# Two normalised products on eight cores: identity from VectorE, one three-bank unit per job, another placement

**Profile.** The page is one execution under the profiler, slowest core; times in us unless marked ns, Lnnn a source line. Parts: engine busy times, 40 slices in busy tenths (PEclk is TensorE's granted clock), DMA queues, the critical chain, the costliest instruction groups (busy, mean ns, idle before and its releaser), DMA issues.

```text
span 136.0 us, 2162 instructions; the slowest of 8 cores (133.1 to 136.0 us)
## 1 busy us (share of the span) xinstructions
PE 106.4 (78%) x584; PEld 64.9 (48%) x584; DVE 96.1 (71%) x243; ACT 74.6 (55%) x198; POOL 70.4 (52%) x149
## 2 busy tenths in 40 slices
PE   5930069943999799999999999999999999975000
PEld 4710066721446254666556565675474567642000
DVE  1064001146877499989999999999999999899600
ACT  3040004503848999989999898937357863520000
POOL 5000000051900769669449793998796995893000
PEclk9998556998559999999999999999999999999955
DMA  3999999999400026464762539836799998999993
GB/s 92 225 281 277 338 328 328 317 351 329 182 5 2 2 58 115 173 116 116 209 152 108 107 71 203 322 65 122 235 184 203 323 339 160 276 211 255 403 386 147
DMA packets 6987, 27.60 MB, mean 203 GB/s; under 512 B 832, under 2 KB 832, under 8 KB 6976
## 3 DMA queue, kind: packets, MB, share of 16 engines
q1 hardware_dynamic: 5040, 19.79, 41.5%
q0 software_dynamic: 1936, 7.68, 29.8%
HBM read 10.36 MB, written 9.44 MB: 146 GB/s over the span
## 4 chain that ended last, share of the span: by engine, by line
PE 47%; issue 24%; DVE 14%; POOL 7%; ACT 1%; DVEq 0%; POOLq 0%
PE z_ps L462 32%; PE rows_ps L446 9%; POOL s_wide L384 7%; DVE z_ps L569 5%; PE z_ps L469 4%; DVE y_sb L569 3%; DVE x_sb L577 2%; PE stat_ps L435 1%; ACT s_rows L352 1%; DVE beta L550 1%; DVE inv_var L522 0%; ACT s_rows L324 0%; DVE stat_ps L542 0%; DVE s_bias L525 0%; DVE warm L592 0%
## 5 line engine op out<-in xcount | busy, mean ns | idle before, releaser
L462 PE MATMUL z_ps<-x_sb,wt 128*128 128x288 f32 x256 | 74.3, 430 | 3.8 <-DVE x_sb L577 3.6
L384 POOL PARTITION_BROADCAST s_wide<-s_rows x128 | 60.1, 596 | 31.5 <-ACT s_rows L352 18.2
L462 PEld LDWEIGHTS z_ps<-x_sb,wt 128*128 128x128 f32 x256 | 46.3, 194 | 29.4 <-DVE x_sb L577 10.4
L569 DVE SCALAR_TENSOR_TENSOR z_ps<-z_ps,beta,s_wide 128x576 f32<-128x576 f32 x38 | 31.1, 819 | 6.4 <-POOL s_wide L384 5.0
L332 ACT ACTIVATE act_junk<-x_sb 128x1152 bf16<-128x1152 f32 x30 | 34.6, 1155 | 1.3 <-DVE x_sb L577 1.3
L577 DVE TENSOR_TENSOR x_sb<-z_ps,x_sb 128x576 f32<-128x576 f32 x38 | 28.7, 756 | 0.6
L446 PE MATMUL rows_ps<-x_sb,summing 128*32 128x288 f32 x256 | 23.7, 443 | 2.8 <-ACT wt L316 2.1
L352 ACT ACTIVATE s_rows<-s_rows,s_bias,inv_var 128x288 f32<-128x288 f32 x32 | 18.5, 619 | 8.5 <-DVE s_bias L525 8.5
L324 ACT ACTIVATE s_rows<-rows_ps 128x288 f32<-128x288 f32 x32 | 12.9, 403 | 15.2 <-PE rows_ps L446 15.0
L569 DVE SCALAR_TENSOR_TENSOR y_sb<-z_ps,beta,s_wide 128x576 f32<-128x576 f32 x26 | 20.5, 810 | 0.6 <-issue 0.3
L390 POOL DMA_DIRECT2D x_sb<-y_sb x13 | 11.8, 933 | 5.7 <-DVE y_sb L569 5.6
(11 more groups left out here) (35 smaller groups left out, 47.4 us busy)
## 6 DMA issues: line engine op xcount, KB each, us to landing
x_sb<-x SPq DMA_DIRECT2D x16, 576.0 KB, 17.4
out<-x_sb SPq DMA_DIRECT2D x15, 576.0 KB, 4.8
x_sb<-y_sb POOLq DMA_DIRECT2D x13, 576.0 KB, 5.8
w_in<-w SPq DMA_DIRECT2D x2, 448.0 KB, 9.6
out<-x_sb SPq DMA_DIRECT2D x2, 288.0 KB, 5.2
b_in<-b POOLq DMA_DIRECT2D x2, 3.5 KB, 7.8
```

The costliest lines, as they stand in the source:

```text
L384: nc.gpsimd.partition_broadcast(s_wide[:, p % S_RING, ROW * j:ROW * (j + 1)], s_rows[row, p % ROW_RING], channels=C).then_inc(s_spread, 1)
L462: mm = nc.tensor.matmul(z_of(p, a)[:, k], wt[:, layer], unit_of(x_sb[:, g], a)[:, k], start=True, stop=True)
L569: nc.vector.scalar_tensor_tensor(out=to, in0=z, scalar=beta[:, column:column + 1], in1=unit_of(s_wide[:, p % S_RING], a), op0=ALU.add, op1 ...
```

**Timings so far.**

| what | before |
|---|---|
| median of 3 runs | 137.21 us (137.18 to 137.91) |
| the profiled execution's own time | 138.11 us |
| its span, slowest core (core 4) | 136.0 us (cores: 133.1 to 136.0) |
| busy PE, DVE, ACT, POOL | 106.4, 96.1, 74.6, 70.4 us |
| first instruction of VectorE's first multiply | 29.04 us |
| last VectorE instruction ends | 128.2 us |
| DMA queues, share of 16 engines' span | loads and stores 41.5%, DMA adds 29.8% |
| mean granted TensorE clock, core 4 | 0.911 |

**Task.**

```python
def layer(x, kernel_w, kernel_b):        # x: (4, 128, 192, 192), float32
    v = groupnorm(x, G=32, eps=1e-5)     # over W: the last axis is cut in 32 groups of 6 columns
    kern = einsum('bchw,fc->bfhw', v, kernel_w) + kernel_b[None, :, None, None]   # f = 128 * 7
    kern = kern.reshape(B, 128, 7, H, W)
    return einsum('bchw,bokhw->bohw', v, kern)   # sum of v over c, times the sum of kern over the 7 taps

x = x + layer(x, L0_w, L0_b)
x = x + layer(x, L1_w, L1_b)
```

**Change tried.** A VectorE identity, units of three banks, ten DMA adds, all tables new.

VectorE makes `ident`: a scan over a column of ones gives 1 to 32 along each row, a 32 by 32 transpose gives the same numbers down the partitions, and four comparisons write the diagonal blocks. GpSimd's memset and `affine_select` go, and GpSimd's wait on them. `UNITS` becomes 1 and `Z_BANKS` 3: a job is one unit of three banks of 384 columns, the ring holds two, and a job takes one multiply and, where VectorE adds, one add, each of 1152 elements a partition; the last store becomes one of the whole group. Ten groups are added by DMA rather than thirteen, one square rather than two is VectorE's, twelve chains stand for thirteen. All tables of order and place are new; the diff shows the short ones.

```diff
@@ -31,46 +31,43 @@
-ORDER = "00010011000101001110100010111111"
-CHAIN_SIZES = (1, 2, 2, 3, 3, 3, 3, 4, 3, 3, 2, 2, 1)
-ADD_BY_DMA = (0, 1, 2, 3, 4, 5, 6, 7, 8, 9, 10, 11, 12)
-SQUARE0_ON_DVE = (0, 1)
...
-ADD_PLACES = {0: 8.05, 1: 15.05, 2: 21.05, 3: 27.05, 4: 31.05, 5: 46.05, 6: 38.05, 7: 46.1, 8: 43.05, 9: 52.05,
-    10: 56.05, 11: 56.1, 12: 58.05}
-STORE_ORDER = (0, 1, 2, 3, 4, 6, 8, 5, 7, 9, 10, 11, 13, 12, 14)
+ORDER = "00010010010110011001001001111111"
+CHAIN_SIZES = (1, 2, 2, 3, 3, 2, 4, 4, 3, 3, 3, 2)
+ADD_BY_DMA = (0, 1, 2, 3, 4, 5, 7, 8, 9, 11)
+SQUARE0_ON_DVE = (0,)
...
+W_PE_PLACES = {("warm up", 0): -0.95, ("turn", 0): -0.8, ("rows", 0): -0.7, ("turn", 1): 2.1}
+ADD_PLACES = {0: 4.05, 1: 7.05, 2: 10.05, 3: 12.05, 4: 12.1, 5: 16.05, 7: 20.05, 8: 23.05, 9: 26.05, 11: 28.05}
+STORE_ORDER = (0, 1, 2, 3, 4, 6, 5, 7, 8, 10, 9, 12, 13, 11, 14)
@@ -78,12 +75,14 @@
 ROW_RING = 12
 S_RING = 3
 Y_RING = 4
-Z_RING = 3
+Z_RING = 2
 
 ROW_AT = 48
 QUADRANT = 32
-Z_BANKS = 2
-UNITS = 2
+Z_BANKS = 3
+UNITS = 1
+
+IDENT_STEPS = 3 + C // QUADRANT
 
 STEPS = ("variance", "guarded variance", "inverse", "bias of s", "mean W 1", "second inverse", "correction", "std",
          "beta")
@@ -204,6 +203,8 @@
         summing = sb("summing", [C, QUADRANT])
         averaging = sb("averaging", [C, C])
         ident = sb("ident", [C, C])
+        along = sb("along", [C, QUADRANT])
+        across = sb("across", [C, QUADRANT])
         z_ps = ctx.enter_context(nc.psum_tensor("z_ps", [C, Z_RING, Z_BANKS, 512], F32))
         rows_ps = ctx.enter_context(nc.psum_tensor("rows_ps", [C, 512], F32))
         stat_ps = ctx.enter_context(nc.psum_tensor("stat_ps", [C, 512], F32))
@@ -374,8 +375,6 @@
         def _(pool):
             def spread(p, a):
 
-                if (p, a) == (0, 0):
-                    pool.wait_ge(ident_ready, 2)
                 if a == 0:
                     pool.wait_ge(rows_scaled, p + 1)
                     wait(pool, y_ready, UNITS * (p + 1 - S_RING))
@@ -392,10 +391,6 @@
 
             for l, b in enumerate((b0, b1)):
                 pool.dma_start(b_in[:, l], b.rearrange("(o k) -> o k", k=TAPS)).then_inc(b_loaded[l], 16)
-            nc.gpsimd.memset(ident[:], 0.0).then_inc(ident_ready, 1)
-            pool.wait_ge(ident_ready, 1)
-            nc.gpsimd.affine_select(out=ident[:], in_=ident[:], compare_op=ALU.not_equal, fill=1.0, base=0,
-                                    pattern=[[-1, C]], channel_multiplier=1).then_inc(ident_ready, 1)
             for h in range(-1, UNITS * len(jobs)):
                 if h >= 0:
                     spread(h // UNITS, h % UNITS)
@@ -407,7 +402,7 @@
             def turn_weights(l):
                 pe.wait_ge(w_loaded[l], 16)
                 if l == 0:
-                    pe.wait_ge(ident_ready, 2)
+                    pe.wait_ge(ident_ready, IDENT_STEPS)
                 elif turn_at > 0:
                     wait_rows_kept(pe, turn_at - 1)
                 for k in range(TAPS):
@@ -486,6 +481,20 @@
 
         @block.vector
         def _(dve):
+            def make_identity():
+
+                nc.vector.memset(ident[:], 0.0).then_inc(ident_ready, 1)
+                dve.wait_ge(consts_ready, 4)
+                nc.vector.tensor_tensor_scan(along[:], warm[:, 0:QUADRANT].bitcast(F32),
+                                             warm[:, 0:QUADRANT].bitcast(F32), 0.0, ALU.mult, ALU.add).then_inc(ident_ready, 1)
+                dve.wait_ge(ident_ready, 2)
+                nc.vector.transpose(across[:], along[:]).then_inc(ident_ready, 1)
+                dve.wait_ge(ident_ready, 3)
+                for j in range(C // QUADRANT):
+                    at = slice(QUADRANT * j, QUADRANT * (j + 1))
+                    nc.vector.tensor_scalar(ident[at, at], along[at], across[at, 0:1], None,
+                                            ALU.is_equal).then_inc(ident_ready, 1)
+
             def sum_biases(l):
                 dve.wait_ge(b_loaded[l], 16)
                 nc.vector.tensor_reduce(b_sum[:, l:l + 1], b_in[:, l], AX.X, ALU.add).then_inc(b_summed, 1)
@@ -593,6 +602,7 @@
             nc.vector.memset(averaging[:], 1.0 / COUNT).then_inc(consts_ready, 1)
             nc.vector.memset(one_col[:], 1.0).then_inc(consts_ready, 1)
             nc.vector.memset(summing[:], 1.0 / QUADRANT).then_inc(consts_ready, 1)
+            make_identity()
             other_work(-1)
             for p in range(len(jobs)):
                 for a in range(UNITS):
```

More of the change, by code:

```diff
@@ L52 @@
-W_PE_PLACES = {("warm up", 0): -0.95, ("turn", 0): -0.8, ("rows", 0): -0.7, ("turn", 1): 1.1}
-STEP_PLACES = ((-0.9, -0.85, -0.8, -0.75, -0.55, -0.45, -0.4, -0.35, -0.3),
[12 rows of a table removed]
-OTHER_DVE_PLACES = {("square", 0): -0.95, ("biases", 0): -0.7, ("square", 1): -0.65, ("rows", 0): -0.6, ("biases",
-    1): -0.5}
-ADD_PLACES = {0: 8.05, 1: 15.05, 2: 21.05, 3: 27.05, 4: 31.05, 5: 46.05, 6: 38.05, 7: 46.1, 8: 43.05, 9: 52.05,
-    10: 56.05, 11: 56.1, 12: 58.05}
-STORE_ORDER = (0, 1, 2, 3, 4, 6, 8, 5, 7, 9, 10, 11, 13, 12, 14)
+ORDER = "00010010010110011001001001111111"
@@ new lines @@
+CHAIN_SIZES = (1, 2, 2, 3, 3, 2, 4, 4, 3, 3, 3, 2)
+ADD_BY_DMA = (0, 1, 2, 3, 4, 5, 7, 8, 9, 11)
+SQUARE0_ON_DVE = (0,)
+ROWS_PLACES = (-0.95, 0.1, 0.25, 0.4, 1.15, 2.2, 3.05, 3.2, 4.1, 7.05, 7.15, 7.3, 8.05, 9.1, 10.1, 12.05, 12.2,
+    12.4, 16.05, 16.15, 16.25, 16.45, 18.05, 20.1, 20.2, 20.35, 21.05, 23.2, 25.05, 26.05, 26.25, 29.05)
+SQUARE_PLACES = (None, 0.2, 0.15, 1.1, 0.3, 2.35, 2.3, 2.05, 2.15, 3.15, 7.1, 7.2, 7.4, 9.05, 7.25, 9.2, 10.05,
+    12.15, 12.1, 16.1, 12.25, 16.2, 16.3, 12.3, 20.05, 16.35, 20.25, 20.4, 23.1, 23.25, 26.1, 26.15)
@@ new lines @@
+MEAN_SQUARE_PLACES = (-0.9, 0.35, 2.25, 4.05, 7.35, 9.15, 12.35, 16.4, 20.15, 23.05, 26.2, 29.1)
+ROOT_PLACES = (-0.85, 1.05, 3.1, 4.15, 7.45, 10.15, 12.45, 16.5, 20.3, 23.15, 26.3, 29.15)
+W_ACT_PLACES = {("weights", 0): 0.05, ("weights", 1): 2.1}
+S_PLACES = (-0.9, -0.75, 0.05, 1.1, 2.05, 2.15, 3.05, 4.05, 4.15, 5.05, 5.1, 6.05, 7.05, 8.05, 9.05, 10.05, 11.05,
+    12.05, 13.05, 14.05, 14.1, 15.1, 16.05, 17.05, 18.1, 19.05, 20.05, 22.05, 23.05, 24.05, 25.05, 26.05)
+STAT_PLACES = (-0.85, 1.05, 2.2, 4.1, 6.1, 8.1, 12.1, 15.05, 18.05, 21.05, 25.1, 27.05)
@@ L75 @@
+W_PE_PLACES = {("warm up", 0): -0.95, ("turn", 0): -0.8, ("rows", 0): -0.7, ("turn", 1): 2.1}
+STEP_PLACES = ((-0.9, -0.85, -0.8, -0.75, -0.55, -0.5, -0.45, -0.4, -0.35),
[11 rows of a table added]
+OTHER_DVE_PLACES = {("square", 0): -0.95, ("biases", 0): -0.7, ("rows", 0): -0.65, ("biases", 1): -0.6}
+ADD_PLACES = {0: 4.05, 1: 7.05, 2: 10.05, 3: 12.05, 4: 12.1, 5: 16.05, 7: 20.05, 8: 23.05, 9: 26.05, 11: 28.05}
+STORE_ORDER = (0, 1, 2, 3, 4, 6, 5, 7, 8, 10, 9, 12, 13, 11, 14)
 WARM_UP = (14,)
```

**Forecast.** It took GpSimd to bound the start, then TensorE and VectorE, both nearly full. From 137.2 us it took 6.7 (start) and 5 (work), giving 125.5, with a little cold-clock time 125 us; range 120.5 to 130.

**Effect.** Change in run time: -13.5%.

The changed kernel takes 0.8646 of the time before (95% interval 0.8563 to 0.8729): 118.75 and 119.31 us, against a median of 137.56 us before, about 18.5 us less. The rows of after are from core 5 of the profiled execution, one of six cores that span 115.3 to 117.5 us there.

What follows compares the result with a forecast made beforehand.

Steps and rivals of the forecast that it cites:

- GpSimd's start: Before VectorE's first multiply: without the affine_select it starts near 22.3 us rather than 29.04, 6.7 us won.
- the second gap looks like a start-up of the broadcast itself and should stay: Before GpSimd's first broadcast: 9.96 us stay, but begin once rows are scaled at 10.4 us, giving 20.4.
- about 7 us less work for VectorE, of which 5 were counted: After the start: fewer, larger multiplies and adds, less a square and chain, plus the identity; TensorE holds much back.
- The clock, put at half a microsecond: At the start: denser work may save a little cold-clock time, taking the sum from 125.5 to 125 us.
- The end of 7.8 us, which was to stay or grow a little: Behind VectorE's last add: 7.8 us stays, or grows a little with a store of the whole group.
- The way to the other side that the prediction named: TensorE and VectorE wait on each other, GpSimd's start-up gap stays: no start gain, some 2 us lost, 139 us; slower 0.04.

**Why the prediction was wrong.**

The prediction said 125 us in a range of 120.5 to 130. The direction was right and GpSimd's start, which it named first, was the main cause, but the time, about 119 us, is below the range. Its sum won 6.7 us at the start, 5 by less work, nothing at the end and half a microsecond by the clock, 12.2 in all. The two profiles differ by 14.3 us at the start, by 0.4 us the other way between VectorE's first multiply and its end, and by 4.5 us behind it, 18.4 in all.

**The main cause.** GpSimd's start. Before the change it had an affine_select ahead of its first broadcast. The operation takes 0.28 us, yet a gap of 14.87 us stood before it and one of 9.96 us behind it, and the first broadcast began at 27.9 us. With the VectorE identity as the only edit to the old kernel, the broadcast began at 10.1 us and the kernel took 121.05 us for 137.77: 16.7 of about 18.5 us. With a useless affine_select on GpSimd in the changed kernel it took 136.1 us, although identity, weights and first product were early there. With four comparisons on GpSimd in its place both gaps stood again (12.85 and 10.68 us). So the two gaps came as a pair with each of the two kinds of operation tried between GpSimd's start and the broadcast.
**The step that failed: "the second gap looks like a start-up of the broadcast itself and should stay".** The prediction kept 9.96 us behind the scaled rows and put the first multiply near 22.3 us, 6.7 us won. It came at 14.70 us (13.0 to 14.7 over the eight cores), 14.3 us won. The broadcasts began at 10.31 us, when their rows were ready, and the multiply waited 1.01 us for TensorE's product. It was also over sooner than the 9.96 us of before: within 7.3 us on the core of the changed kernel where the rows came first. A gap of the kind "issue" was read as a property of the operation behind it; it belonged to the order of the operations and to what they could overlap with. This one step is 7.6 us, more than the whole miss of 6.

**The second term that failed: about 7 us less work for VectorE, of which 5 were counted.** The prices of one instruction held: 1422 ns for a multiply (1420 taken) and 1356 ns for an add (1360 taken). The sum did not. VectorE's busy time fell from 96.1 to 93.8 us, 2.4. The mean times of before count an overlap twice: an add of 576 elements lasts 0.76 us, but the next instruction starts 0.67 us after the add's start. By busy times of whole kernels the larger units save 5.1 us (97.1 to 92.0), the three adds that VectorE took over cost 3.5 (90.2 to 93.8), and the identity costs 1.0 (96.1 to 97.1); the rest, 1.7 us less, is left for the square and the chain that went. And none of it shortened the kernel between first multiply and VectorE's end: 99.5 us for 99.1. With the identity alone that stretch was 96.6 to 97.4 us over the cores, in the changed kernel 99.0 to 99.5 on the six with the higher clock: 3.3 us less busy time went with a stretch longer by about 2.2 us. VectorE is busy in it for only 16.24 of 20 us from 50 to 70 us, where with the identity alone it was 19.58.

**The clock, put at half a microsecond.** With the identity alone the stretch between first multiply and VectorE's end was 2.5 us shorter than before (96.6 for 99.1), and TensorE's granted clock from 35 to 50 us was 1.00 for 0.83. The clock and the earlier start were not tried apart, so that it stays open how much of the 2.5 us is the clock's.

**The end of 7.8 us, which was to stay or grow a little.** It shrank to 3.3 us. With three more groups added by DMA in the changed kernel it was 9.1 us and the kernel took about 124.3 us, 5 more: the last stores stood behind a DMA add that took up to 8.3 us to land. Fewer DMA adds cost VectorE 3.5 us of work, of which 1.4 lengthen the stretch up to its end, and free the end of the store queue. It is the smaller part of the gain: beyond the identity alone the whole rest brings about 2 us (0.8646 against 0.879 of the time before, from two executions of the changed kernel), by medians over the cores an end shorter by 4.7 us, less a stretch between first multiply and VectorE's end longer by 2.2 and a first multiply later by 0.6.

**The way to the other side that the prediction named: a ring of two large units makes the engines wait for each other, and GpSimd's gap takes its old time.** The second half did not happen, the first broadcast came at 10.31 us. The first half was real, but smaller than what the start gave. The larger units with the old tables mapped to them took 127.6 us, 6.6 over the identity alone, with 11.6 us of waits of VectorE for products and broadcasts. The new tables and the ten adds together more than win that back.

**What to carry to other kernels.**

Look at a GpSimd gap whose releaser is "issue" together with the operations on both sides: one short operation of another kind, put before the kind that the kernel lives on, cost two gaps of 8 to 16 us here, and making the same 128 by 128 constant on VectorE cost about 1 us. Before crediting work taken off a busy engine, check by its busy time in each stretch whether it would end earlier at all, and look behind its last instruction: there three DMA adds made the end 5.8 us longer and saved 1.4 us ahead of it. Larger units with a shorter ring and the old order were a loss of 6.6 us here, although they saved 5.1 us of VectorE's busy time.

**What the runs showed of the hardware.**

On all eight cores of the four kernels that have an affine_select or a comparison ahead of the first broadcast (the one before, the changed one with the old identity, with a useless affine_select, and with comparisons on GpSimd), GpSimd's gaps were 12.8 to 15.9 us before that operation and 8.4 to 10.8 us before the broadcast behind it. In the four kernels without one the first broadcast started 7.2 to 8.8 us behind GpSimd's previous instruction, each time released by its rows. TensorE's granted clock was 0.50 (1.2 GHz) while it turned the weights at 18.09 us, after 9.34 us of idleness, and 1.00 (2.4 GHz) when it turned them soon behind the warm-up; the same fourteen matmuls took 3.33 and 1.81 us. Near the end of the kernel with large units and old tables, TensorE had been idle for 2.73 us, and its next six products took 3.87 us where six take 2.18 to 2.20:

```profile
113.86 3.87 PE L462 MATMUL z_ps<-x_sb,wt 128*128 128x384 f32 x6 [2.73 <-DVE x_sb L591]
```

The granted clock was 1.00 up to them and 0.57 in the 3.9 us of these products, and four of their six weight loads took 0.34 us each, where the mean of that kernel's is 0.19. The products behind the wait of 2.73 us thus took 1.7 us longer (3.87 less 2.2).
